# Rows of a recommendation tower turned two units ahead in place of three, with root and scaling one slot later

## The diff under test

The transposes and the gram product in slot u are those of unit u + 2 in place of u + 3. The reduction of unit u + 2 moves from the start to the end of VectorE's slot, and root and scaling of that unit follow at the start of the next slot; on ScalarE the root moves ahead of the copies of the slot. The preamble prepares one unit less. The squares of the dense part get a buffer of their own, where before they used `prod`, which the gram reduction uses.

```diff
-        x_sq = prod[:]
+        x_sq_mem = sb("x_sq_mem", [P, X_CHUNK])
+        x_sq = x_sq_mem[:]
...
 # TensorE, body
-                    ahead = not (at_end(i) and s >= 5)
+                    ahead = not (at_end(i) and s >= 6)
                     y_mm(u, s % 2)
                     if ahead:
-                        v, h = (s + 3) % 4, (s + 3) // 4
+                        v, h = (s + 2) % 4, (s + 2) // 4
                         pe.wait_ge(gathered[h % 2][v], (i + 1 + h // 2) * 16 * (GROUPS[v][1] - GROUPS[v][0]))
-                        transposes(u + 3, h % 2, v)
+                        transposes(u + 2, h % 2, v)
                     if not (at_end(i) and s == SLOTS - 1):
                         u_mm(u + 1, (s + 1) % 4)
...
-                        gram_mm(u + 3, v)
+                        gram_mm(u + 2, v)
                     head_slots(i, head_late, s)
                     z_mm(u, s % 2)
...
-            first_group(2)
...
 # ScalarE, body
-                    split = not (at_end(i) and s >= 6)
+                    if not (at_end(i) and s == SLOTS - 1):
+                        row_std_f(u + 1, (s + 1) % 4)
                     head_slots(i, head_early, s)
...
                     put_x(u, s % 2, i, s // 4, s % 4)
-                    if split:
-                        row_std_f(u + 2, (s + 2) % 4)
                     y_square(u)
-                    if not (at_end(i) and s >= 5):
-                        turn_copy(u + 3, (s + 3) % 4)
+                    if not (at_end(i) and s >= 6):
+                        turn_copy(u + 2, (s + 2) % 4)
...
 # ScalarE, preamble
-            row_std_f(1, 1)
...
-            turn_copy(2, 2)
...
 # VectorE, body
-                    split = not (at_end(i) and s >= 6)
-                    h, v = (s + 2) // 4 % 2, (s + 2) % 4
-                    if split:
-                        gram_reduce(u + 2, h, v)
-                        scale_rows(u + 2, h, v)
+                    if not (at_end(i) and s == SLOTS - 1):
+                        scale_rows(u + 1, (s + 1) // 4 % 2, (s + 1) % 4)
                     head_slots(i, head_early, s)
...
                     y_reduce(u)
                     normalise(u, s % 2)
+                    if not (at_end(i) and s >= 6):
+                        gram_reduce(u + 2, (s + 2) // 4 % 2, (s + 2) % 4)
...
 # VectorE, preamble
-            scale_rows(1, 0, 1)
```

## The program it belongs to

```python
e = stack([tbl_n[ids[:, n]] for n in range(26)], axis=1)      # 2048 x 26 x 64
x = layer_norm(dense_t @ Wd.T, gd, bd)                        # 2048 x 128
y = layer_norm(einsum('bnd,ed->bne', e, Ws), gs, bs)
y = layer_norm(einsum('bne,pn->bep', y, Wsi), gsi, bsi)
T = concatenate([x[:, None, :], swapaxes(y, 1, 2)], axis=1)   # 33 items of 128
Z = einsum('bnd,bmd->bnm', T, T)
z = layer_norm(Z[:, TRIL_I, TRIL_J] @ Wl.T, gl, bl) * mask
h = maximum(concatenate([z, dense_t], axis=1) @ W_top1 + b_top1, 0)
h = maximum(h @ W_top2 + b_top2, 0)
out = h @ W_top3
```

## Where the time went without the edit

| what | value |
|---|---|
| median of 3 executions | 599.3 us (597.52 to 600.5) |
| the profiled execution, its own time | 601.88 us |
| the profiled execution, its span | 600.1 us |
| TensorE matmul busy | 525.4 us (88%) |
| GpSimd busy | 403.5 us (67%) |
| VectorE busy | 353.7 us (59%) |
| ScalarE busy | 298.3 us (50%) |
| granted TensorE clock, mean | 0.949 |

### Its profile

The page is one execution under the profiler, slowest core; times in us unless marked ns, Lnnn a source line. Parts: engine busy times, 40 slices in busy tenths (PEclk is TensorE's granted clock), DMA queues, the critical chain, the costliest instruction groups (busy, mean ns, idle before and its releaser), DMA issues.

```text
span 600.1 us, 18235 instructions
## 1 busy us (share of the span) xinstructions
PE 525.4 (88%) x7507; PEld 405.3 (68%) x7507; DVE 353.7 (59%) x583; ACT 298.3 (50%) x704; POOL 403.5 (67%) x420
## 2 busy tenths in 40 slices
PE   1567988889898989898969999998989989899986
PEld 1436566667676768676747877776867777677765
DVE  6537678866566657566535767674666656565300
ACT  1224746554555546555524656554645545555422
POOL 5777777777777777777777777777777777750000
PEclk9767989999899989999987999998999989899988
DMA  7512152323224151424232142424142423213210
GB/s 217 169 26 64 26 118 37 66 57 65 59 43 81 27 95 26 87 38 82 42 68 58 29 84 37 88 37 93 31 81 42 75 48 66 59 31 59 40 31 1
DMA packets 118184, 37.18 MB, mean 62 GB/s; under 512 B 99154, under 2 KB 110034, under 8 KB 117842
## 3 DMA queue, kind: packets, MB, share of 16 engines
q1 hardware_dynamic: 104498, 22.30, 18.0%
q0 software_dynamic: 13312, 13.66, 12.7%
q10 hardware_dynamic: 288, 0.01, 0.0%
HBM read 27.01 MB, written 8.92 MB: 60 GB/s over the span
## 4 chain that ended last, share of the span: by engine, by line
POOL 47%; PE 30%; issue 16%; DVE 2%; DMA 2%; ACT 2%; ACTq 0%
POOL rows L423 47%; PE head_ps L540 6%; PE head_ps L518 5%; PE u_ps L475 4%; PE y_ps L492 3%; PE z_ps L503 3%; PE front_ps L451 2%; PE head_ps L548 2%; PE front_ps L443 2%; PE y_ps L489 1%; DMA rows<-in_table,idx_all 1%; DVE items L893 1%; PE head_ps L555 1%; DVE y_sum L886 1%; PE head_ps L525 0%
## 5 line engine op out<-in xcount | busy, mean ns | idle before, releaser
L423 POOL DMA_INDIRECT rows<-in_table,idx_all x416 | 403.3, 970 | 131.6 <-issue 125.3
L886 DVE TENSOR_REDUCE y_sum<-y_sq 128x32 f32<-128x1024 f32 x64 | 77.9, 1216 | 28.3 <-ACT y_sq L700 28.0
L475 PE MATMUL u_ps<-pat,rows_n 128*64 128x192 f32 (+4 forms) x1024 | 87.9, 318 | 0.0
L443 PEld LDWEIGHTS front_ps<-eye_sb,rows 128*128 128x128 f32 x208 | 23.6, 151 | 89.2 <-DMA rows<-in_table,idx_all 60.4
L475 PEld LDWEIGHTS u_ps<-pat,rows_n 128*64 128x64 f32 x1024 | 74.7, 146 | 12.8 <-issue 11.0
L893 DVE TENSOR_TENSOR items<-y_ps,y_inv 128x1024 f32<-128x1024 f32 x64 | 78.4, 1225 | 2.7
L700 ACT ACTIVATE y_sq<-y_ps 128x1024 f32<-128x1024 f32 x64 | 65.4, 1021 | 26.6 <-PE y_ps L492 26.6
L712 ACT ACTIVATE pair_mem<-z_ps 128x272 f32<-128x272 f32 x64 | 41.1, 642 | 69.0 <-PE z_ps L503 69.0
L443 PE MATMUL front_ps<-eye_sb,rows 128*128 128x128 f32 x208 | 40.0, 309 | 38.3 <-DMA rows<-in_table,idx_all 34.1
L492 PE MATMUL y_ps<-u_sb,ws_g 64*128 64x512 f32 x256 | 69.4, 603 | 1.2 <-issue 1.2
L876 DVE RECIPROCAL row_inv<-row_std 128x8 f32<-128x8 f32 (+1 forms) x64 | 12.4, 194 | 90.3 <-ACT row_std L683 90.3
(11 more groups left out here) (120 smaller groups left out, 687.6 us busy)
## 6 DMA issues: line engine op xcount, KB each, us to landing
spill<-pair_mem SPq DMA_DIRECT2D x64, 136.0 KB
rows<-in_table,idx_all POOLq DMA_INDIRECT x416
dense_mem<-in_dense SPq DMA_DIRECT2D x4, 512.0 KB, 4.6
dense_sb<-in_dense SPq DMA_DIRECT2D x32, 64.0 KB
packed<-spill SPq DMA_DIRECT2D x64, 30.0 KB
head_mem<-in_wl SPq DMA_DIRECT2D x1, 1280.0 KB
w_sb<-in_w SPq DMA_DIRECT2D x1, 1280.0 KB
packed<-spill SPq DMA_DIRECT2D x16, 54.0 KB
```

The costliest lines, as they stand in the source:

```text
L423: pool.indirect_dma_start(rows[h][:, t, :], None, table, bass.IndirectOffsetOnAxis(ap=idx_all[:, at:at + 1], axis=0)).then_inc(gathered[h] ...
L443: ins = nc.tensor.transpose(front_ps[:, m * P:(m + 1) * P], src, eye_sb[:])
L475: ins = nc.tensor.matmul(u_ps[64 * x:64 * x + 64, (lo - b0) * PROJ:(hi - b0) * PROJ], rows_n[:, ch * CHUNK_TILES + t, :], pat[:, t, lo - t ...
L886: V.tensor_reduce(out=y_sum[:], in_=y_sq[:], axis=AX, op=ALU.add).then_inc(y_summed, 1)
```

## Expected

The prediction took GpSimd's gathers of table rows to pace the kernel: 7.5 us saved up to slot 61's product, less about 0.7 us given back, made 6.8 us, from 599.3 to about 592.5 us, range 589.5 to 597.0.

## On the chip

Run time went down by 1.3%.

| | before | after |
|---|---|---|
| median | 599.9 us (4 runs) | 591.8 us (4 runs) |
| ratio, 95% interval | | 0.9865 (0.9822 to 0.9909) |
| span of the profiled execution | 600.1 us | 591.8 us |
| GpSimd busy | 403.5 us | 403.8 us |
| TensorE busy | 525.4 us | 518.1 us |

The change saved 8.1 us in the medians; by the interval of the ratio, 5.5 to 10.7 us.

The account below looks back on a forecast made before the run.

Parts of the forecast that it names:

- The gathers set the pace: Whole kernel: GpSimd issues one gather every 1.25 us, the last of 416 at 534.43 us; the change leaves that pace alone.
- TensorE gets one slot ahead by giving up waits: TensorE's slots: it must be one slot further on, 7 to 8 us; the waits it loses are worth twice that.
- 7.5 us saved up to the product of slot 61: Slot 61: last rows turned at about 537.5 us, product reached at about 538.1 against 545.63, 7.5 us saved.
- 0.7 us given back by the gram work that slot 61 now has: Slot 61: the product with the gram matrix and its reduction, now also there, give back about 0.7 us.
- The rest of the 54.5 us behind that product stays: Tail behind the product of slot 61: the rest of it, 54.5 us, stays as it was.
- The way to end slower: the product of rows waits for the scaling of the same slot, 0.4 us in each of 64 slots: Each slot: scaling takes 3.2 us, TensorE covers about 2.8; 26 us eat all waits, end near 601 us; slower: 0.05.

## Afterwards

### Why the prediction was right

The prediction said: GpSimd's gathers set the pace, the change lets TensorE be one slot further on when the last rows land, so the end comes about 6.8 us sooner, 592.5 us in all. Measured: 591.8 us against 599.9 us, a gain of 8.1 us with an interval of 5.5 to 10.7 us. The main cause of the gain is this one slot. With only the wait for gathered rows put back to three units ahead, and the rest of the change kept, the kernel took 600.25 us, ratio 1.0 (0.9976 to 1.0023) to the kernel before; with the new order and buffer of the change and the old lead it took 598.62 us, ratio 0.9984 (0.9962 to 1.0006).

- *The gathers set the pace.* Right. GpSimd started its last gather at 534.43 us before and 534.73 us after, one every 1.25 us, and with half of the gathers left out from the third block on the kernel before took 559.72 us, 40 us less. The Trainium skill's "Perfetto Trace Analysis", in Engine Utilization, says that in a well-optimized kernel "at least one of the engines should approach full utilization". Here TensorE comes nearest to that, with 88%, and yet the engine that paced is GpSimd, which shows 67% busy: it has 0.30 us between gathers that count as idle, and is done at about 535 us of 600.
- *TensorE gets one slot ahead by giving up waits.* This step failed. The prediction let TensorE win the 7 to 8 us from its waits for rows, so these should have shrunk. They grew, from 24.4 to 28.3 us between 100 us and the end, and from 34.1 to 36.9 us over the whole kernel. TensorE had its slot from the outset: the preamble no longer waits for the rows of the third unit, and the first square of the second norm starts at 32.71 us in place of 40.46. From there both kernels follow the same gathers, one slot apart, and the start hid the wrong step, because it gave what the waits were to give. Whether TensorE would have won the slot from its waits without this start was not tried. The start alone does not do it: with the wait put back the first square still came 5.0 us sooner than before, and nothing was left of that by slot 2.
- *7.5 us saved up to the product of slot 61.* It was 6.2 us (545.63 to 539.39 us). The prediction let TensorE turn the last rows the moment they landed, at about 537.5 us; it came there at 538.91 us, without a wait, on its own pace. After the wait of 2.80 us that ended at 514.82 us, the granted clock from 514.8 to 518 us was 0.54 of full speed, near the lower of its two levels (1.2 GHz), and 16 matmuls of the row product took 2.16 us; from 532 to 534 us it was 1.00, the upper level (2.4 GHz), and 16 of the same shape took 1.26 us. That is 0.9 us of the 1.4 us by which it came later than forecast. The Trainium skill's "TensorE: Matmul & The Clock Gate", in What's actually happening, says that the default state is throttled and activity releases it; the low clock right behind the wait, 0.54, agrees.
- *0.7 us given back by the gram work that slot 61 now has.* Nothing was given back. From the product of slot 61 to the last pairs it took 17.4 us before (545.63 to 563.06) and 17.0 us after (539.39 to 556.43). Together these two terms came to 6.6 us, near the 6.8 us forecast, each being off the other way; that the sum came out so well is luck.
- *The rest of the 54.5 us behind that product stays.* In the two profiled executions the part behind the last pairs took 35.4 us in place of 37.0, with the same 241 matmuls and a granted clock of 0.95 in place of 0.91. That the change has a share in this is not shown: with the wait put back, and with the old lead under the new order, this part took 35.8 and 35.7 us, also at 0.95, and the medians of these kernels cannot be told from the one before.
- *The way to end slower: the product of rows waits for the scaling of the same slot, 0.4 us in each of 64 slots.* It was rightly put second. TensorE waited for scaled rows 6.0 us in all, in 6 waits, all of them in the first eight slots, up to 100 us. The prediction counted 2.8 us on TensorE between the gram product and the next product of rows; in the changed kernel the median over 62 slots was 4.4 us, with three of them under 3.2 us, as head layers stand between. And the chain from gram product to scaled rows fell from 3.2 to 2.7 us for a group of eight, because the root now stands ahead of the copies in ScalarE's order. With half the gathers, where TensorE sets its own pace, sixteen slots took 115.8 us without the change and 115.7 us with it.

### What to carry to other kernels

Where a stream with a fixed pace feeds a pipeline, the time is the end of the stream plus the work behind its last item. A lead shorter by one stage took 6.6 us from that work here, while TensorE's busy share stayed at 88%. To see whether a gain comes from a later wait or from a new order, put back the wait alone: here that told 592 from 600 us. When a lead is cut, look at the start too, since the first item is then used a slot sooner as well; this is how TensorE came to be a slot ahead.

### What the runs showed of the hardware

Where the loop turns back for its second round (slot 31 to 32) TensorE stood about 4 us, released by nothing that the profile shows. From 290 to 325 us, before and then after (waits of TensorE, us in total, times, longest us):

```profile
PE y_ps L489 <- issue: 4.1, 1, 4.1
PE y_ps L492 <- issue: 1.2, 1, 1.2
```

```profile
PE y_ps L490 <- issue: 4.0, 1, 4.0
```

The timelines of TensorE show a second stop in the kernel before. The four projection matmuls of slot 32 came in two pairs there and took 5.1 us up to the next instruction (311.45 to 316.56 us); in the changed kernel they came in one piece and took 1.9 us (305.27 to 307.14):

```profile
311.45 1.91 PE L492 MATMUL y_ps<-u_sb,ws_g 64*128 64x512 f32 x2
314.55 2.07 PE L492 MATMUL y_ps<-u_sb,ws_g 64*128 64x512 f32 x2 [1.20 <-issue]
```

```profile
305.27 1.94 PE L493 MATMUL y_ps<-u_sb,ws_g 64*128 64x512 f32 x4
```

The square of slot 32 starts 16.7 us after that of slot 31 before (299.93 to 316.66) and 12.9 us after it in the changed kernel (294.31 to 307.25); with half the gathers it is 15.7 and 12.5 us. In the full kernel this is made up again in the waits for rows: by slot 43 the lead over the kernel before is back at 6.3 us (399.19 against 392.94). Where gathers no longer pace the kernel it stays: with half the gathers the difference grows from 2.66 us at slot 31 to 7.32 us at slot 33 and is 7.30 us at slot 63. The second stop is most of it. In the one profiled execution of each, it stands in all three kernels that turn the rows three units ahead, the one with the new order too (311.75 to 315.08 us between the two pairs there), and in none of the three that turn them two units ahead, the one with the wait put back among them. So it goes with TensorE's own sequence of instructions and not with the order on the other engines or the wait. What releases TensorE there is not shown.
